# Attention and expert layer: batch 0's rows centred only, its middle norms in pairs, and the first two expert steps reordered

### What is the reference?

```python
def attn(x, Wq, bq, Wk, bk, Wv, bv, Wo, bo):      # 16 heads of 16, 512 tokens, 256 columns
    Q, K, V = relu(x @ Wq.T + bq), relu(x @ Wk.T + bk), x @ Wv.T + bv    # then split by head
    decay = exp(-pos / n)
    Q, K = Q * decay, K * decay
    KV, Ksum = einsum('bhnd,bhne->bhde', K, V), K.sum(axis=2)
    Z = 1 / (einsum('bhnd,bhd->bhn', Q, Ksum)[..., None] + 1e-6)
    return (einsum('bhnd,bhde->bhne', Q, KV) * Z).heads_joined() @ Wo.T + bo

def ffn(x, gate_w, gate_proj, up_proj, down_proj):   # 32 experts of 96, the best 8 per token
    p = softmax(x @ gate_w.T); top_w, top_i = top_k(p, 8); comb = scatter(top_w / sum(top_w))
    glu = silu(einsum('th,ehi->eti', x, gate_proj)) * einsum('th,ehi->eti', x, up_proj)
    return einsum('eth,te->th', einsum('eti,eih->eth', glu, down_proj), comb)

x = x + layernorm(attn(layernorm(x)))                # x: 2 batches of 512 x 256
x = x + layernorm(ffn(layernorm(x)))                 # layernorm without gain or bias
```

### What was edited?

Batch 0's input rows are only centred in front of the key, value and query products. The root of the variance multiplies keys and values as they leave PSUM, and the queries by a turned copy of the roots, which GpSimd spreads and TensorE turns. GpSimd makes the identity. The first loads are cut by tile of tokens and by half of the contraction; GpSimd forms all low halves of the key and value weights. The two middle norms of batch 0 go by pairs of tiles. The expert weights' splits and the first two steps' products change places. The core of the diff:

```diff
 sync (loads)
-            sp.dma_start(x_sb[:, 0, 0:2], x0_rows[:, 0:2]).then_inc(x_in[0][0], 16)
-            sp.dma_start(w_att[:, :, D_MODEL:2 * D_MODEL], w_qkvo[:, :, D_MODEL:2 * D_MODEL]).then_inc(wk_in, 16)
-            sp.dma_start(mats[:, :], c_mats).then_inc(mats_in, 16)
-            sp.dma_start(w_att[:, :, 2 * D_MODEL:QKV], w_qkvo[:, :, 2 * D_MODEL:QKV]).then_inc(wv_in, 16)
+            sp.dma_start(x_sb[:, 0, 0], x0_rows[:, 0]).then_inc(x_first[0], 16)
+            sp.dma_start(w_att[:, 1, KV], w_qkvo[:, 1, KV]).then_inc(wkv_in[1], 16)
+            sp.dma_start(x_sb[:, 0, 2:4], x0_rows[:, 2:4]).then_inc(x_back_in, 16)
+            sp.dma_start(mats[:, P:], c_mats[:, P:]).then_inc(masks_in, 16)
 gpsimd
+            nc.gpsimd.memset(ident, 1.0).then_inc(ident_ready, 1)
+            nc.gpsimd.affine_select(ident, ident, pattern=[[-1, P]], compare_op=ALU.is_equal, fill=0.0, base=0,
+                                    channel_multiplier=1).then_inc(ident_ready, 1)
...
+            for k in range(KD):
+                pool.wait_ge(wkvH_ready, k + 1)
+                nc.gpsimd.tensor_tensor(wL[:, k, KV], w_att[:, k, KV], wH[:, k, KV], ALU.subtract).then_inc(wkvL_ready, 1)
             inverse_root(LN_IN[0], slice(0, 2))
             inverse_root(LN_IN[1], slice(2, TILES))
...
+            for n, pair in ((0, FRONT), (1, BACK)):
+                r = slice(pair[0], pair[1] + 1)
+                pool.wait_ge(ln_rstd, n + 1)
+                nc.gpsimd.tensor_copy(root_rows[:, r], rstd[:, LN_IN[n], r].unsqueeze(2).to_broadcast([P, 2, P])
+                                      ).then_inc(root_rows_ready, 1)
             inverse_root(LN_IN[2])
             low_gu(0, 0, 0)
+            for n, pair in zip(LN_ATT0 + LN_X10, (FRONT, BACK) * 2):
+                inverse_root(n, slice(pair[0], pair[1] + 1))
             low_gu(1, 1, 1)
-            inverse_root(LN_ATT[0])
-            inverse_root(LN_X1[0])
 tensor
-            pe.wait_ge(ln_var, 1)
-            warm(WARM_STEP)
-            pe.wait_ge(ln_rstd, 1)
-            warm(WARM_STEP)
-            pe.wait_ge(mats_in, 16)
+            pe.wait_ge(ident_ready, 2)
             turn_first(range(2))
             warm(WARM_STEP)
             first_keys_values()
             keys_values(0, range(2, TILES))
             queries(0, range(1))
+            turn_roots()
             pe.wait_ge(kv_biased, TILES)
             queries(0, range(1, KD))
             states(0)
+            pe.wait_ge(roots_ready, 1)
 scalar
+            def center_input(t, ready, n):
+                act.wait_ge(ready, 16)
+                nc.scalar.activation(y_sb[:, 0, t, :], x_sb[:, 0, t, :], ACT.Copy, scale=-1.0 / D_MODEL,
+                                     accum_out=shift[:, LN_IN[0], t:t + 1]).then_inc(x_summed, 1)
+                act.wait_ge(x_summed, n)
+                nc.scalar.activation(y_sb[:, 0, t, :], x_sb[:, 0, t, :], ACT.Identity,
+                                     bias=shift[:, LN_IN[0], t:t + 1]).then_inc(y_back, 1)
...
             split_gu(3, 1, 3)
             split_dn(1, 1, 1)
+            act.wait_ge(ffn_in[1], 16)
+            split_gu(4, 0, 4)
             high_glu(0, 0)
             high_glu(1, 1)
             silu(0, 2)
-            act.wait_ge(ffn_in[1], 16)
-            split_gu(4, 0, 4)
+            split_gu(5, 1, 5)
+            silu(1, 3)
             split_dn(2, 0, 2)
             high_glu(0, 2)
-            silu(1, 3)
-            split_gu(5, 1, 5)
             split_dn(3, 1, 3)
 vector
+            take_stats(LN_IN[0], rows(x_sb, 0), (0,), x0_here)
+            dve.wait_ge(dve_local, aggregate(LN_IN[0], 0))
+            nc.vector.tensor_scalar(y_sb[:, 0, 0, :], x_sb[:, 0, 0, :], mv[:, LN_IN[0], 0, 0:1], None,
+                                    ALU.subtract).then_inc(y_front, 1)
+            take_stats(LN_IN[0], rows(x_sb, 0), (1,), x0_here)
+            dve.wait_ge(yT_psum, 1)
+            nc.vector.tensor_copy(half_of(zH, 0, True, 0), turned_half(BANK_TURNED_Y, True, 0)).then_inc(yH_ready, 1)
             low_turned(0, BANK_TURNED_Y, yH_ready, yL_ready, range(1), wide=True)
-            dve.wait_ge(wvH_ready, 1)
-            nc.vector.tensor_tensor(wL[:, :, v_cols], w_att[:, :, v_cols], wH[:, :, v_cols],
-                                    ALU.subtract).then_inc(wvL_ready, 1)
...
+            low_turned(0, BANK_TURNED_Y, yH_ready, yL_ready, range(1, 2), wide=True)
             take_stats(LN_IN[2], rows(x_sb, 1), FRONT, x1_here)
-            low_turned(0, BANK_TURNED_Y, yH_ready, yL_ready, range(1, 2), wide=True)
             keys_values(0, range(1))
...
             ln_apply(LN_IN[2], y_sb[:, 1], rows(x_sb, 1), y_front)
+            scale_queries()
...
-            low_output_weights()
             states(0)
             low_turned(1, BANK_TURNED_Y, yH_ready, yL_ready, range(1), wide=True)
+            low_output_weights()
             attention(0)
...
             projection(0, range(2))
             keys_values(1, range(1, 2))
+            mean_squares(LN_ATT0[0], FRONT, 0, att_squared)
             projection(0, range(2, TILES))
-            mean_squares(LN_ATT[0], 0, att_squared)
-            residual(0, range(TILES))
+            residual(0, FRONT)
+            mean_squares(LN_ATT0[1], BACK, 0, att_squared)
             keys_values(1, range(2, 3))
-            mean_squares(LN_X1[0], 1, x1_squared)
+            residual(0, BACK)
+            mean_squares(LN_X10[0], FRONT, 1, x1_squared)
             keys_values(1, range(3, TILES))
-            expert_input(0)
+            mean_squares(LN_X10[1], BACK, 1, x1_squared)
+            first_expert_input(FRONT, FRONT)
+            first_expert_input(BACK, BACK[:1])
...
             times_weight(0, 0)
+            times_weight(1, 1)
             low_glu(0, 0)
-            times_weight(1, 1)
             low_glu(1, 1)
 vector, new or changed functions
+            def scale_queries():
+                dve.wait_ge(roots_ready, 1)
+                for m in range(KD):
+                    dve.wait_ge(q_psum, m + 1)
+                    nc.vector.tensor_tensor(qT[:, 0, m, :], q_bank(0, m), roots.rearrange("p t c -> p (t c)"),
+                                            ALU.mult).then_inc(q_scaled, 1)
 keys_values
+                    if b == 0:
+                        dve.wait_ge(ln_rstd, t // 2 + 1)
+                        nc.vector.scalar_tensor_tensor(kv[:, b, t, :, 0:P], product, rstd[:, LN_IN[t // 2], t:t + 1], bias,
+                                                       ALU.mult, ALU.add).then_inc(kv_biased, 1)
```

More of the change, by code:

```diff
@@ L35 @@
 GROUP = CHUNKS // W_GROUPS
-NORMS = 4 * BATCHES + 2
+NORMS = 4 * BATCHES + 4
 LN_IN = (0, 1, 2)
-LN_ATT, LN_X1, LN_MOE = (3, 5), (4, 6), (7,)
-LN_LAST = (8, 9)
+LN_ATT0, LN_X10 = (3, 4), (5, 6)
+LN_ATT1, LN_X11, LN_MOE = 7, 8, (9,)
+LN_LAST = (10, 11)
 LN_EPS = 1e-5
@@ L134, in attention_moe_kernel @@
         outT = turned[:, 0]
+        root_rows, roots = (att[:, 1, n:n + 2].rearrange("p a c -> p (a c)").rearrange("p (t c) -> p t c", t=TILES)
+                            for n in (0, 2))
+        KV = slice(D_MODEL, QKV)
         lastH, lastL = guH[:, 0, 0:D_MODEL], guL[:, 0, 0:D_MODEL]
@@ L181, in attention_moe_kernel @@
         FIRST = 16
-        WARM_START, WARM_STEP = 8, 2
-        x_in = [[sem(f"x_in{b}_{n}") for n in range(2)] for b in range(BATCHES)]
+        WARM_START, WARM_STEP = 7, 2
+        x_first = [sem(f"x_first{t}") for t in range(2)]
+        x_back_in = sem("x_back_in")
+        x1_in = [sem(f"x1_in{n}") for n in range(2)]
+        x_summed = sem("x_summed")
+        x_mean = sem("x_mean")
         wq_in = sem("wq_in")
-        wk_in = sem("wk_in")
-        wv_in = sem("wv_in")
+        wkv_in = [sem(f"wkv_in{k}") for k in range(KD)]
         wo_in = sem("wo_in")
@@ L194, in attention_moe_kernel @@
         x1_squared = sem("x1_squared")
-        mats_in = sem("mats_in")
+        ident_ready = sem("ident_ready")
+        masks_in = sem("masks_in")
         bq_in = sem("bq_in")
@@ L214, in attention_moe_kernel @@
         wqL_ready = sem("wqL_ready")
[L215 to L218, removed]
+        wkvH_ready = sem("wkvH_ready")
+        wkvL_ready = sem("wkvL_ready")
+        root_rows_ready = sem("root_rows_ready")
+        roots_psum = sem("roots_psum")
+        roots_ready = sem("roots_ready")
+        q_scaled = sem("q_scaled")
         yT_psum = sem("yT_psum")
@@ L278, in moe_rows, with shifts @@
                     for t, n in enumerate(MOE_BANKS[b])]
+        def shifts(n):
+            return n + 1 - len(LN_IN[:2])
         x0_rows = x[0].rearrange("(t p) d -> p t d", p=P)
@@ L299, in _ @@
             sp.dma_start(bq_sb[:, :], bias_q).then_inc(bq_in, 16)
-            load_x(1)
+            x1_rows = x[1].rearrange("(t p) d -> p t d", p=P)
+            for n in range(2):
+                sp.dma_start(x_sb[:, 1, 2 * n:2 * n + 2], x1_rows[:, 2 * n:2 * n + 2]).then_inc(x1_in[n], 16)
             sp.dma_start(w_att[:, :, QKV:], w_qkvo[:, :, QKV:]).then_inc(wo_in, 16)
```

(148 more changed lines are left out.)

33 lines of the change are left out of this document (14 added, 19 removed).

### Where does the old version spend its time?

One profiled execution on the slowest core, in us unless ns is written; L12 is line 12 of the kernel. 1 busy time (PEld: TensorE's weight loads), 2 busy tenths in 40 slices (PEclk: granted clock), 3 DMA queues, 4 the chain that ended last, 5 costly groups with the idle time before them and its releaser, 6 DMA issues.

```text
span 252.9 us, 3857 instructions
## 1 busy us (share of the span) xinstructions
PE 244.3 (97%) x1176; PEld 201.0 (80%) x1176; DVE 175.0 (69%) x352; ACT 136.5 (54%) x271; POOL 126.5 (50%) x113
## 2 busy tenths in 40 slices
PE   7999999997999999999999999999999999999992
PEld 2688979985888888888888888888888888888792
DVE  3778679666799668487666558976666665666676
ACT  2585581817565565485555445555455555545432
POOL 1422311326767555446565538655565747465522
PEclk9999999999999999999999999999999999999998
DMA  6999920075000000003540000110000000000002
GB/s 204 352 428 424 419 93 3 10 193 139 0 3 1 0 3 0 0 0 78 157 111 0 0 3 0 43 43 0 0 0 0 0 0 0 0 0 0 0 3 83
DMA packets 8645, 17.64 MB, mean 70 GB/s; under 512 B 2488, under 2 KB 5688, under 8 KB 7864
## 3 DMA queue, kind: packets, MB, share of 16 engines
q1 hardware_dynamic: 8072, 16.95, 19.7%
q10 hardware_dynamic: 560, 0.52, 0.6%
HBM read 16.29 MB, written 1.18 MB: 69 GB/s over the span
## 4 chain that ended last, share of the span: by engine, by line
PE 81%; DVE 6%; DMA 4%; ACT 4%; issue 2%; POOL 1%; SPq 1%; DVEq 0%; ACTq 0%
PE psum L423 49%; PE psum L412 29%; DMA w_att<-in_w_qkvo 2%; DMA turned<-comb_rows 1%; DMA comb_rows<-comb_turned 1%; PE psum L604 1%; DVE y_sb L1082 1%; PE psum L438 1%; ACT y_sb L779 1%; PE psum L613 1%; DVE glu L1206 1%; POOL guL L348 1%; DVE zL L1037 1%; DVE rden L1077 0%; DVE den L1071 0%
## 5 line engine op out<-in xcount | busy, mean ns | idle before, releaser
L348 POOL TENSOR_TENSOR guL<-w_raw,guH 128x512 fp32r<-128x512 f32 x48 | 64.4, 1342 | 89.9 <-ACT guH L799 89.9
L423 PE MATMUL psum<-zH,guH 128*128 128x512 f32 x192 | 75.3, 392 | 0.0
L423 PE MATMUL psum<-zH,guL 128*128 128x512 f32 x192 | 74.8, 389 | 0.0
L412 PE MATMUL psum<-split 128*128 128x512 f32 x270 | 68.7, 391 | 1.4 <-POOL split L352 1.4
L1182 DVE TENSOR_TENSOR split<-glu,split 128x512 fp32r<-128x512 f32 x47 | 46.4, 988 | 26.5 <-ACT split L825 26.4
L412 PEld LDWEIGHTS psum<-split 128*128 128x128 f32 x270 | 50.5, 188 | 12.1 <-POOL split L352 1.8
L423 PE MATMUL psum<-zL,guH 128*128 128x512 f32 x192 | 59.2, 390 | 0.0
L352 POOL TENSOR_TENSOR split<-w_raw,split 128x256 fp32r<-128x256 f32 x47 | 49.8, 1060 | 12.0 <-ACT split L804 12.0
L825 ACT CAST split<-glu 128x512 fp32r<-128x512 f32 x47 | 29.2, 621 | 29.3 <-DVE glu L1192 22.6
L799 ACT CAST guH<-w_raw 128x512 fp32r<-128x512 f32 (+1 forms) x48 | 29.9, 622 | 26.1 <-PE psum L423 26.1
L819 ACT ACTIVATE glu<-psum 128x512 f32<-128x512 f32 x47 | 28.0, 597 | 26.5 <-PE psum L423 18.6
(11 more groups left out here) (120 smaller groups left out, 207.0 us busy)
## 6 DMA issues: line engine op xcount, KB each, us to landing
w_raw<-in_ffn_w SPq DMA_DIRECT2D x6, 1536.0 KB, 17.0
turned<-comb_rows SPq DMA_DIRECT2D x12, 128.0 KB, 3.2
kv<-comb_rows SPq DMA_DIRECT2D x12, 128.0 KB, 3.1
w_att<-in_w_qkvo SPq DMA_DIRECT2D x4, 256.0 KB, 4.8
x_sb<-in_x SPq DMA_DIRECT2D x3, 256.0 KB, 4.8
out<-att SPq DMA_DIRECT2D x6, 128.0 KB, 1.7
turned<-comb_rows SPq DMA_DIRECT2D x8, 64.0 KB, 2.2
kv<-comb_rows SPq DMA_DIRECT2D x8, 64.0 KB, 2.6
```

The lines of the kernel that those rows point to most:

```text
L348: nc.gpsimd.tensor_tensor(guL[:, j, :], w_raw[:, c, 0:GU], guH[:, j, :], ALU.subtract).then_inc(guL_ready, 1)
L412: return nc.tensor.matmul(dst, lhs, rhs, start=start, stop=stop)
L423: mm = nc.tensor.matmul(dst, a, right[second], start=start and n == 0, stop=stop and n == last)
```

### How fast was the old version?

| | before |
|---|---|
| median of 3 runs | 254.47 us |
| profiled execution, its own time | 254.69 us |
| its span in the trace | 252.9 us |
| TensorE products busy | 244.3 us (97%) |
| VectorE busy | 175.0 us (69%) |
| ScalarE busy | 136.5 us (54%) |
| GpSimd busy | 126.5 us (50%) |
| granted TensorE clock | 0.997 |

### What was predicted before the run?

The prediction took TensorE to bound the kernel, having work almost all the time up to the expert loop. Gains of 0.5 + 0.4 + 1.3 = 2.2 us took 254.47 us to 252.3 us, range 250.8 to 253.4 us.

### Did it help?

The edit hardly moved the run time (-0.13%).

The changed kernel takes 254.20 us, the median of 20 runs (253.85 to 254.55), beside 254.47 us for the kernel before, also of 20 (254.22 to 254.79). The ratio is 0.9987 with a 95% interval of 0.9981 to 0.9993: some 0.3 us faster, where 2.2 us were forecast. 254.20 us lies above the range. The profiled execution took 254.09 us, with a span of 252.3 us.

What follows compares the result with a forecast made beforehand.

Steps and rivals of the forecast that it cites:

- third term: First expert steps: early split and adjacent weight products bring step 2's low down weights over 1.5 us forward, worth 1.3 us.
- first term: Head: TensorE's first product comes 2.4 us earlier, but only 0.5 us of this is left at the attention rows.
- the head's 2.4 us: Head: TensorE's first real product starts at about 5.9 us, 2.4 us earlier than its 8.33 us before.
- second term: Middle: norms in pairs free batch 1's biased keys from the second mean squares, removing a 0.4 us wait.
- stated way to a slower kernel: Before attention rows: query scaling on VectorE and moved low weights delay them about 2.5 us, giving 255.3 us; slower: 0.06.
- faster case: Head: VectorE's chain lets more of the 2.4 us through, making 250.7 us possible; no separate chance given.

### Why was the prediction wrong?

The prediction was a sum of three terms: 0.5 us from the head, 0.4 us from the middle norms in pairs, 1.3 us from the reordered first expert steps; 252.3 us against 254.20 us measured. The third term failed, and with its sign.

**The main cause.** VectorE stood still behind GpSimd. The early split of step 4's gate and up weights starts GpSimd's subtraction for them while VectorE multiplies the gated rows of the first two steps by their routing weights. The second of these products took 1.79 us instead of 0.69 us, and the subtraction for the low half of step 2's gated rows took 1.59 us, not 0.69, beside GpSimd's subtraction for step 5. TensorE needed 6.14 us for the stretch from the first down product to step 4's gate product, against 5.75 us before the change. With GpSimd's subtraction for step 4 cut to 4 columns both products with the routing weights took 1.29 us together instead of 2.40, and the stretch 5.21 us. With step 5's cut as well, TensorE had no listed wait there, the stretch was 4.35 us, and the kernel took 252.74 us at a ratio of 0.9909, a gain of 2.3 us. That is 1.40 us less for the stretch than before the change: without the collisions the third term would have had its size. With the whole computation kept and only the subtraction for step 2's down weights put ahead of the one for step 4's gate and up weights on GpSimd, the ratio was 0.9952, against 0.9987 for the change as it was made.

**The third term: the low half of step 2's down weights comes forward by over 1.5 us against a wait of 1.4 us, worth 1.3 us.** The wait that this named did go: it is not among TensorE's waits after. The step that failed was pricing VectorE's products at their durations of before, when GpSimd was idle beside them. The half ended at 59.19 us instead of 60.63, 1.44 us earlier, but 0.96 us of that came with the head and the middle. And it was no longer what TensorE waited for: the high and the low half of step 2's gated rows were, by 0.9 and 0.4 us. The sum had not asked when these rows come; in the kernel before their high half was done at 60.26 us, only 0.37 us ahead of the down weights. The term measured -0.39 us in the trace. With the first steps' order of before put back on ScalarE and VectorE, and the rest of the change kept, the kernel took 253.75 us, ratio 0.9965, a gain of 0.9 us, so the reordering cost the change more than half of that.

The collision could have been read from the trace of the kernel before. In its head a VectorE subtraction, the very one that the prediction let VectorE shed, took 1.20 us, where a subtraction of the same size took 0.69 us at 55.53 us. It ended 0.55 us after GpSimd's end (10.03 and 9.48 us):

```profile
8.19 1.29 POOL L366 TENSOR_TENSOR split<-w_att,split 128x512 fp32r<-128x512 f32 x1 [0.60 <-DVE y_sb L1016]
...
8.83 1.20 DVE L1276 TENSOR_TENSOR split<-w_att,split 128x512 fp32r<-128x512 f32 x1
```

**The first term: of the head's 2.4 us only 0.5 lasts.** The course that it described was there. The first product came 2.08 us earlier (8.33 to 6.25 us), not 2.4. VectorE's statistics of batch 1 began at 10.51 us beside 10.43, the biased keys and values ended 0.70 us earlier where I gave 1.0, with a new wait of TensorE for them, 0.34 us at 15.09 us, that I had not named; and the attention rows, now right behind the low output weights, began 0.37 us earlier. TensorE reached the turning of the last attention rows at 23.75 us instead of 24.26, which is 0.51 us.

**The second term: the 0.4 us wait for batch 1's biased keys goes.** It went. TensorE began batch 1's states 1.11 us earlier than before, 0.60 us more than at the attention rows. Part of that was given back, and the first down product came 0.96 us earlier in all. A collision stands in between: a VectorE instruction of 2 columns with two inputs in SBUF took 1.16 us beside a GpSimd subtraction, where its like took 0.16 us for 4 columns before. What this collision is worth alone was not measured by a run.

```profile
34.44 1.27 POOL L362 TENSOR_TENSOR guL<-w_raw,guH 128x512 fp32r<-128x512 f32 x1
34.57 1.16 DVE L1196 SCALAR_TENSOR_TENSOR shift<-shift,rstd 128x2 f32<-128x2 f32 x1 [0.33 <-POOL rstd L357]
```

These two lines are from the timeline of the changed kernel. Its like in the timeline of the kernel before, with GpSimd done:

```profile
35.58 0.16 DVE L1134 SCALAR_TENSOR_TENSOR shift<-shift,rstd 128x4 f32<-128x4 f32 x1 [0.60 <-POOL rstd L343]
```

**The stated way to a slower kernel,** that scaling the queries and the moved low weights push the attention rows back by 2.5 us, did not happen: they came earlier. The sum of the first two terms was 0.9 us and the trace has 0.96 us at the first down product. That they agree so well is partly luck, as the parts were 0.51 us, 0.60 us and 0.15 us lost again. The range of 250.8 to 253.4 us ended too low because it held no case in which the third term turns negative; and the faster case that the prediction named, 250.7 us, lay outside it.

### What carries over to other kernels?

Before an operation of GpSimd is moved earlier, look at what VectorE does at its new time: an instruction of VectorE with two inputs in SBUF took longer here where a subtraction of GpSimd had begun ahead of it, 1.79 us instead of 0.69. Price such a move with the duration of the GpSimd operation added to the VectorE operation that it can meet, and follow the chain from there, because removing one collision may only shift it to the next operation. A wait that is removed is worth no more than the distance to the next arrival that the same products need.

### What did the runs show of the hardware?

What the collision costs goes by the time that GpSimd's instruction has left, and not by the work of the instruction that waits: 128x2 elements took 1.16 us and ended 0.02 us after GpSimd's subtraction, and 128x512 took 1.79 us and ended 0.55 us after it. In the trace of the kernel before, 38 VectorE instructions of 128x512 with both inputs in SBUF that began during a GpSimd subtraction ended 0.53 to 0.56 us after its end. Not every GpSimd instruction held VectorE up so: at 80.68 us there, during the power of a few columns that forms the roots (79.89 to 81.27 us), such a product took its usual 0.69 us. The collision strikes GpSimd too: the subtraction for step 3's down weights, which began at 60.40 us beside VectorE's low half, took 1.18 us, against 0.72 us for the one of the same size at 59.91 us in the trace of before. VectorE instructions with an input in PSUM stayed clear of it: in the trace of the kernel before, 13 instructions of 128x512 with one input in PSUM began after a GpSimd subtraction and ended before it did, and each took 0.68 or 0.69 us, as at 58.91 us, where GpSimd worked from 58.56 to 59.94 us. No run changed this alone.

The head was less steady than I had thought. In six profiled executions with the same head, the first down product came between 55.25 and 56.04 us. In the fastest of them two filler products at 5.07 us took 0.59 us, in the slowest, at 5.56 us, 1.06 us, with a granted clock of 1.00 (the level of 2.4 GHz) in the rows of both; and the first weights' cast waited between 0.25 us and 1.32 us for its load. Positions from single profiles here are good to some tenths of a microsecond, no better.
